# Key permutation by transposition, need-ordered loads, first features copied by ACT and row sums moved among DVE's waits, in an attention and mixture-of-experts kernel

### What does this kernel compute?

```python
f   = layernorm(x)
h   = tanh((ctx @ Ws)[:, None, :, :] + (f @ W)[:, :, None, :] + b)     # [8, 512, 77, 512]
rho = h @ w + (1 - mask) * -1e30
att = softmax(rho)
t   = att @ ctx
x   = x + tanh(t @ Wcw + bcw) * f + tanh(t @ Wcb + bcb)
g   = layernorm(x).reshape(4096, 512)
probs = softmax(g @ gate_w.T + gate_b)         # 8 experts, the best one is taken
slot  = position within the expert, capacity 640
y   = (relu(g @ w1[e] + b1[e]) @ w2[e] + b2[e]) * top_prob   # FF = 2048, per expert
x   = x + y
```

### What does the change do?

- The keys of each batch are put in order by a PE transposition whose identity operand is replaced by the permutation matrix, where a plain matmul did it.
- Ws is loaded ahead of x of batch 0 and of W. Five small loads (gate weights, b1, two biases, gate_b) leave ACT's DMA list for SP's, behind x of batch 2, and get a semaphore of their own; four stay.
- PE transposes batch 0's tokens in the middle of the key projection by Ws, and ACT splits them there; batch 1's are transposed ahead of the small gate-logit product of batch 0.
- ACT copies the projected features of batches 0 and 1 out of PSUM, DVE did; ACT normalises batch 3 after the first key group, not before it.
- DVE computes the row sums of batches 3 to 7 one batch at a time between other steps, and their means and inverse roots in one pass for all five; statistics of batches 1 and 2 come after the split of batch 0.
- The first tanh no longer waits for the statistics of all batches, and DVE no longer waits for the blanking of the dispatch buffer.
- b1 is transposed at the end of the attention loop, no longer in the prelude. Tiles of the prelude and the loop share memory in another arrangement.

```diff
--- before.py
+++ after.py
@@ -82,6 +82,7 @@
         gwT = sb("gwT", [P, DC, E])
         fold_e = sb("fold_e", [P, E])
         gb_row = sb("gb_row", [P, E])
+        b1rows = sb("b1rows", [E * NF, P])
         mask_i = sb("mask_i", [T, B], i32)
         maskf = sb("maskf", [T, B])
         active = sb("active", [T, B])
@@ -138,21 +139,20 @@
         ctx_sb = part(prelude, "ctx_sb", [T, B, D])
         W_sb = part(prelude, "W_sb", [P, DC, D])
         perm = part(prelude, "perm", [T, B, T])
+        ctxT = part(prelude, "ctxT", [P, DC, B, T])
+        gw_rows = part(prelude, "gw_rows", [E, D])
         gate_sel = part(prelude, "gate_sel", [P, 2, P])
         gate_rows = part(prelude, "gate_rows", [P, 2, HB_ * T])
-        ctxT = part(prelude, "ctxT", [P, DC, B, T])
-        b1rows = part(prelude, "b1rows", [E * NF, P])
-        gw_rows = part(prelude, "gw_rows", [E, D])
         blank = part(prelude, "blank", [P, PAY])
         prelude.close()
 
 
         h_ring = part(attention, "h_ring", [P, G, DC, S])
         rho_rows = part(attention, "rho_rows", [P, S])
+        featT1 = part(attention, "featT1", [P, DC, S])
         z = part(attention, "z", [P, NI, T])
         pw = part(attention, "pw", [P, 2, NI, T])
-        featT1 = part(attention, "featT1", [P, DC, S])
-        part(attention, "apart_from_prelude", [P, 3008])
+        part(attention, "apart_from_prelude", [P, 1496])
         logit_rows = part(attention, "logit_rows", [P, S])
 
 
@@ -204,7 +204,9 @@
         s_mask = sem("mask_loaded")
         s_ctx = [sem(f"keys_loaded_{hf}") for hf in (0, 1)]
         s_Ws = sem("key_projection_loaded")
-        s_ldw = sem("small_weights_loaded")
+        s_ldw = sem("key_side_columns_loaded")
+        s_ldl = sem("gate_rows_and_biases_loaded")
+        s_b1 = sem("b1_transposed")
         s_ldW = sem("W_loaded")
         s_x = [sem(f"x_loaded_{n}") for n in range(B)]
         s_blank = sem("slots_blanked")
@@ -316,10 +318,17 @@
             for hf in (0, 1):
                 some = slice(hf * HB_, (hf + 1) * HB_)
                 sp.dma_start(ctx_sb[:, some, :], ctx[some].rearrange("b t d -> t b d")).then_inc(s_ctx[hf], 16)
+            sp.dma_start(Ws_sb, Ws.rearrange("(c p) e -> p c e", p=P)).then_inc(s_Ws, 16)
             load_x(0)
             sp.dma_start(W_sb[:, :, :], W.rearrange("(c p) e -> p c e", p=P)).then_inc(s_ldW, 16)
-            sp.dma_start(Ws_sb, Ws.rearrange("(c p) e -> p c e", p=P)).then_inc(s_Ws, 16)
-            for n in range(1, B):
+            for n in range(1, 3):
+                load_x(n)
+            sp.dma_start(gw_rows[:, :], gate_w).then_inc(s_ldl, 16)
+            sp.dma_start(b1rows[:, :], b1.rearrange("e (f p) -> (e f) p", p=P)).then_inc(s_ldl, 16)
+            sp.dma_start(bc_col[:, 0:1], bcw.rearrange("(a o) -> a o", a=1).broadcast_to([P, 1])).then_inc(s_ldl, 16)
+            sp.dma_start(bc_col[:, 1:2], bcb.rearrange("(a o) -> a o", a=1).broadcast_to([P, 1])).then_inc(s_ldl, 16)
+            sp.dma_start(gb_row[:, :], gate_b.rearrange("(a o) -> a o", a=1).broadcast_to([P, E])).then_inc(s_ldl, 16)
+            for n in range(3, B):
                 load_x(n)
 
             def load_w1(e, i, k):
@@ -422,7 +431,7 @@
             pool.memset(blank[:, PAY - 1:PAY], BIG).then_inc(s_const, 1)
             pool.sem_inc(s_yfree, 1)
             pool.wait_ge(s_const, 17)
-            pool.wait_ge(s_ldw, 9 * 16)
+            pool.wait_ge(s_ldl, 5 * 16)
             pool.wait_ge(s_x[B - 1], 16)
             pool.dma_start(buf.rearrange("(s p) d -> p s d", p=P),
                            blank[:, None, :].broadcast_to([P, E * NS, PAY])).then_inc(s_blank, 16)
@@ -486,8 +495,6 @@
 
         @block.scalar
         def _(act):
-            act.dma_start(gw_rows[:, :], gate_w).then_inc(s_ldw, 16)
-            act.dma_start(b1rows[:, :], b1.rearrange("e (f p) -> (e f) p", p=P)).then_inc(s_ldw, 16)
             act.dma_start(w_col[:, :], w.rearrange("(c p) o -> p (c o)", p=P),
                           allow_slow_non_contiguous=True).then_inc(s_ldw, 16)
             act.dma_start(b_col[:, :], b.rearrange("o (c p) -> p (o c)", p=P),
@@ -496,9 +503,6 @@
                           allow_slow_non_contiguous=True).then_inc(s_ldw, 16)
             act.dma_start(wc_col[:, 1, :], Wcb.rearrange("o (c p) -> p (o c)", p=P),
                           allow_slow_non_contiguous=True).then_inc(s_ldw, 16)
-            act.dma_start(bc_col[:, 0:1], bcw.rearrange("(a o) -> a o", a=1).broadcast_to([P, 1])).then_inc(s_ldw, 16)
-            act.dma_start(bc_col[:, 1:2], bcb.rearrange("(a o) -> a o", a=1).broadcast_to([P, 1])).then_inc(s_ldw, 16)
-            act.dma_start(gb_row[:, :], gate_b.rearrange("(a o) -> a o", a=1).broadcast_to([P, E])).then_inc(s_ldw, 16)
 
             def x_highs(n):
 
@@ -531,23 +535,30 @@
                 act.activation(gate_rows[:, hf, :], bk[:, 0:HB_ * T], ACT.Copy).then_inc(s_preF, 1)
             act.wait_ge(s_ldW, 16)
             act.activation(W_high[:, :, :], W_sb[:, :, :], ACT.Copy).then_inc(s_Wsplit, 1)
-            act.wait_ge(s_ldw, 9 * 16)
+            act.wait_ge(s_ldw, 4 * 16)
             for c in range(DC):
                 for hf in (0, 1):
                     bk = filled()
                     act.activation(txtT[:, c, hf * HB_:(hf + 1) * HB_, 0:T],
                                    bk[:, 0:HB_ * T].rearrange("p (b t) -> p b t", b=HB_),
                                    ACT.Identity, bias=b_col[:, c:c + 1]).then_inc(s_preF, 1)
+                if c == DC // 2 - 1:
+                    x_highs(0)
             assert f == PRE_FILLS
             act.wait_ge(s_preF, PRE_FILLS)
-            x_highs(0)
+
+            def evac_f(n):
+
+                for c in range(DC):
+                    act.wait_ge(s_ffull, n * DC + c + 1)
+                    act.activation(featT[n % 2][:, c, :], bankA[c], ACT.Copy).then_inc(s_ffree, 1)
+
+            evac_f(0)
             act.wait_ge(s_Wsplit, 2)
             x_highs(1)
             act.wait_ge(s_lnx, 3)
             normalise(2)
-            normalise(3)
             act.wait_ge(s_ctl, 1)
-            act.wait_ge(s_lnx, B - 1)
 
             def key_groups(bb):
                 n = act.value_load(ctl[0:1, 0, bb:bb + 1], min_val=1, max_val=NG if bb < B - 1 else NG - APART)
@@ -565,7 +576,8 @@
                     ins.then_inc(s_h, 1)
 
             def keys(bb, n, k0):
-                act.wait_ge(s_ffree, DC * (bb + 1))
+                if bb > 1:
+                    act.wait_ge(s_ffree, DC * (bb + 1))
                 with act.Fori(0, n) as g:
                     if bb == B - 1:
                         some_keys(bb, k0, g + APART, range(G))
@@ -588,9 +600,16 @@
                 act.activation(lge[bb % 2][:, :, :], lgd[bb % 2][:, :, :], ACT.Exp).then_inc(s_lge, 1)
 
             n, k0 = key_groups(0)
+            act.wait_ge(s_ffree, DC)
             for bb in range(B - 2):
                 keys(bb, n, k0)
                 n, k0 = key_groups(bb + 1)
+                if bb == 0:
+                    evac_f(1)
+                    act.wait_ge(s_ffree, 2 * DC)
+                    act.wait_ge(s_lnx, 4)
+                    normalise(3)
+                    act.wait_ge(s_ldl, 5 * 16)
                 if 1 <= bb:
                     score_exp(bb - 1)
                 if 2 <= bb:
@@ -619,6 +638,7 @@
             gate_exp(B - 1)
 
             act.wait_ge(s_counts, B)
+            act.wait_ge(s_b1, 2)
             for q in range(PS.shape[1]):
                 ins = act.activation(PS[:, q, :].rearrange("p (a q) -> p a q", q=P),
                                      ones[:, None, :].broadcast_to([P, 512 // P, P]), ACT.Copy, scale=0.0)
@@ -778,12 +798,17 @@
                     chain.link(dve.scalar_tensor_tensor(y, t1, 1.5, y, ALU.add, ALU.mult))
                 return y, v
 
-            def moments(chain, batches):
-
-                for n in batches:
-                    dve.wait_ge(s_x[n], 16)
-                    for i in range(NI):
-                        ins = dve.bn_stats(ln_st[:, n, i, :], x_all[:, n, i, 0:D])
+            def row_sums(n):
+
+                dve.wait_ge(s_x[n], 16)
+                for i in range(NI):
+                    ins = dve.bn_stats(ln_st[:, n, i, :], x_all[:, n, i, 0:D])
+                return ins
+
+            def moments(chain, batches, summed=0):
+
+                for n in batches[summed:]:
+                    ins = row_sums(n)
                 chain.link(ins)
                 for n in batches:
                     for i in range(NI):
@@ -834,12 +859,11 @@
 
             moments(pre, [0])
             normalise(0)
-            moments(pre, [1])
             dve.wait_ge(s_Wsplit, 1)
             dve.tensor_tensor(W_low[:, :, :], W_sb[:, :, :], W_high[:, :, :].bitcast(fp32), ALU.subtract)\
                .then_inc(s_Wsplit, 1)
 
-            dve.wait_ge(s_ldw, 9 * 16)
+            dve.wait_ge(s_ldw, 4 * 16)
```

(44 more changed lines are left out.)

### What did one profiled run look like?

The page is one execution under the profiler, slowest core; times in us unless marked ns, Lnnn a source line. Parts: engine busy times, 40 slices in busy tenths (PEclk is TensorE's granted clock), DMA queues, the critical chain, the costliest instruction groups (busy, mean ns, idle before and its releaser), DMA issues.

```text
span 1202.5 us, 20184 instructions
## 1 busy us (share of the span) xinstructions
PE 1082.6 (90%) x5929; PEld 861.0 (72%) x5930; DVE 682.8 (57%) x1434; ACT 575.7 (48%) x923; POOL 108.4 (9%) x222
## 2 busy tenths in 40 slices
PE   6978898899786349999999999999999999999995
PEld 5755465466432137888889998889999999888994
DVE  6765163466164435567565445767445544576864
ACT  2227989868869424434433333443333333344541
POOL 0000001122034210001001000101000100010101
PEclk9999999999987659999999999999999999999998
DMA  9830000111013334235234223535222422253330
GB/s 306 302 139 1 0 36 1 71 71 71 0 71 136 122 105 156 74 105 174 84 105 151 70 70 101 196 114 180 70 70 70 166 70 70 92 195 119 131 123 22
DMA packets 79513, 126.51 MB, mean 105 GB/s; under 512 B 7766, under 2 KB 40662, under 8 KB 79474
## 3 DMA queue, kind: packets, MB, share of 16 engines
q1 hardware_dynamic: 68433, 99.92, 24.7%
q0 software_dynamic: 8336, 26.01, 5.9%
q10 hardware_dynamic: 2704, 0.10, 0.2%
HBM read 91.62 MB, written 37.90 MB: 108 GB/s over the span
## 4 chain that ended last, share of the span: by engine, by line
PE 56%; issue 3%; DVE 2%; DMA 2%; ACT 0%; POOL 0%; DVEq 0%; POOLq 0%; ACTq 0%; SPq 0%
PE PS L1375 29%; PE PS L1424 26%; DMA xin<-dispatched 1%; PE PS L1363 1%; DVE hh L1051 1%; DVE y_out L1094 1%; DVE xl L1071 0%; ACT relu_out L649 0%; POOL out_dram L480 0%; DVE y_out L1081 0%; DVE w2l L1042 0%; DMA dispatched<-x_all,slot_idx 0%; PE PS L1390 0%; DVE hx L1065 0%; POOL dispatched L469 0%
## 5 line engine op out<-in xcount | busy, mean ns | idle before, releaser
L649 ACT ACTIVATE relu_out<-PS,b1T 128x512 f32<-128x512 f32 (+1 forms) x256 | 137.3, 580 | 432.6 <-PE PS L1375 365.2
L563 ACT ACTIVATE h_ring<-featT,txtT 128x512 f32<-128x512 f32 x400 | 246.7, 708 | 41.8 <-PE PS L1286 30.4
L1375 PE MATMUL PS<-xh,w1h 128*128 (+2 forms) x704 | 235.0, 334 | 9.3 <-DVE xl L1071 5.3
L1375 PE MATMUL PS<-xh,w1l 128*128 (+2 forms) x704 | 234.4, 333 | 0.0
L1375 PE MATMUL PS<-xl,w1h 128*128 (+2 forms) x704 | 234.0, 332 | 0.0
L1051 DVE CAST hh<-relu_out 128x512 fp32r<-128x512 f32 x192 | 82.2, 428 | 250.8 <-ACT relu_out L649 250.8
L1424 PE MATMUL PS<-w2h,hh 128*128 128x512 f32 x506 | 203.1, 401 | 0.0
L1424 PE MATMUL PS<-w2l,hh 128*128 128x512 f32 x506 | 197.9, 391 | 0.0
L1424 PE MATMUL PS<-w2h,hl 128*128 128x512 f32 x506 | 197.6, 391 | 0.0
L1375 PEld LDWEIGHTS PS<-xh,w1h 128*128 128x128 f32 x704 | 133.6, 190 | 19.8 <-issue 12.5
L1375 PEld LDWEIGHTS PS<-xl,w1h 128*128 128x128 f32 x704 | 133.6, 190 | 6.7
(11 more groups left out here) (192 smaller groups left out, 1138.8 us busy)
## 6 DMA issues: line engine op xcount, KB each, us to landing
w1s<-in_L_ffn_w_dram SPq DMA_DIRECT2D x64, 512.0 KB, 4.3
w2s<-in_L_ffn_w_dram SPq DMA_DIRECT2D x64, 512.0 KB, 3.6
dispatched<-blank POOLq DMA_DIRECT2D x1, 10320.0 KB, 33.5
xin<-dispatched SPq DMA_DIRECT2D x7, 1290.0 KB, 7.6
x_all<-in_x_dram SPq DMA_DIRECT2D x8, 1024.0 KB, 15.8
out_dram<-x_all SPq DMA_DIRECT2D x8, 1024.0 KB, 4.8
b2wide<-in_L_ffn_b_dram SPq DMA_DIRECT2D x8, 256.0 KB, 8.0
xin<-dispatched SPq DMA_DIRECT2D x5, 258.0 KB, 3.9
```

The source lines that it names most:

```text
L563: ins = act.activation(h_ring[:, t, c, :], featT[bb % 2][:, c, :], ACT.Tanh, bias=txtT[:, c, bb, col])
L649: ins = act.activation(relu_out[:, f, cols], src, ACT.Relu, bias=b1T[:, ds(j * QF + f, 1)])
L1375: ins = pe.matmul(dst, wt[k][:, c, f * P:(f + 1) * P], xt[:, ds(e % 2, 1), c, a:z].rearrange("p k n -> p (k n)"), start=(c == 0 and m == 0 ...
```

### What were the times without the change?

| what | us |
|---|---|
| time, median of 3 runs (lowest to highest) | 1203.68 (1202.88 to 1204.52) |
| the profiled execution: its time, and its span in the trace | 1204.33, 1202.5 |
| PE, DVE, ACT, POOL busy in the span | 1082.6, 682.8, 575.7, 108.4 |
| first projection of tokens starts on PE | 48.26 |
| first tanh starts on ACT | 90.30 |
| first expert product's stage, roughly from | 430 |

### What was expected?

The chain of PE, DVE and ACT before the loop's first projection at 101.33 us sets the time; -10.8 to the first token projection, -7.8 to batch 2's transposition and 1.5 for the ring give -20.1, hence 1184, range 1178 to 1192.

### What happened to the run time?

New time over old: 0.9824, so faster.

The kernel after takes 1182.3 us in the median (1181.75 to 1184.76), the kernel before took 1203.28 in the same comparison: a ratio of 0.9824, with an interval of 0.981 to 0.9838, so 21.0 us less. The profiled execution took 1181.75 us with a span of 1180.0, against 1204.33 and 1202.5.

The account below looks back on a forecast made before the run.

Parts of the forecast that it names:

- The keys: Six batches' matmuls 10.52 us, about 14 for eight; transposed, 0.65 a batch with ACT's copy; some 9.7 us saved.
- The early tanh: Batch 0's tanh, waiting until 90.30, should start near 61; ring full when PE comes, worth 1.5 us before 101.33.
- ACT's freedom from DMA issue: Key stage: ACT freed earlier of DMA issue, counted with the faster transposed keys in the saving of some 9.7 us.
- Batch 0 transposed in the middle of the key projection, Ws loaded first: Before the first token projection: hides batch 0's split, PE's 2.1 us wait for DVE; loads behind Ws charged with 1.
- The 1 us charged for W and x landing later: Before the first token projection: W and x of batch 0 land behind Ws, charged as a loss of 1.
- From the first token projection to batch 2's transposition: Up to 93.05: row sums in gaps and copies on ACT leave some 37 us for 44.8, so -7.8.
- The 88.31: End of the last statistics before the change; feature copies on DVE and b1 still stand between it and 93.05.
- the prediction's 37 us for the stretch: First token projection to batch 2's transposition: PE's own work and short waits, some 37 us for 44.8.
- just in time: Ahead of batch 2's transposition: ACT's copy of batch 1's features follows the 9.91 of tanh and ends just in time.
- The rest shifts: Everything behind the loop's first projection at 101.33 us depends on it in a chain and moves with it; expert stage only shifts.
- b1's transposition at the loop's end is free: At the attention loop's end: b1's transposition fits a wait there.

### Why was the prediction right, and which terms were mis-sized?

The forecast was 1184, with 20.1 us less; measured were 1182.3 and 21.0 less. The main cause of the outcome is that the chain of work through PE is 23.8 us shorter where the loop's first projection begins (101.33 before, 77.51 after), and that the rest of the kernel only shifts. Of this, 11.7 us arise up to the first token projection, 9.2 of them because the keys are transposed and their loads come in time, which works only together. The other 12.1 arise behind it, above all because DVE works out the statistics of batches 3 to 7 in one pass: put back batch by batch, they lengthened this stretch by 10.6 us, and the kernel took 1193.45 us. The early tanh and the copies on ACT are needed for it as well.

The prediction named these causes. Its terms miss by 0.5 to 1.8 us each: they add up to 20.1 where 23.8 are found at the loop's first projection. That the total comes within 0.9 of the measured one is in part luck, for 1.4 us are lost again behind that point, and the medians differ by 1.5 less than the spans of the two profiled executions (22.5).

**The keys: forecast 9.7 us saved, found 9.2.** The prediction took 0.65 us a batch for transpositions with their copies; in the trace after eight batches take 5.24, which is that. That makes 8.8 of the 9.7 (14 less 5.2); the other 0.9, for ACT's freedom from DMA issue, it did not work out. It named that freedom as a condition, and the runs show how hard that condition is. The start of the first products of the transposed keys, in us:

| keys permuted by | DMA lists of before | DMA lists of after |
|---|---|---|
| plain matmul | 24.90 | 24.14 |
| transposition | 23.41 (all nine small loads waited for), 20.94 (only the four needed) | 15.70 |

The transposition by itself saves 1.49 us, the loads by themselves 0.76; both together save 9.20. Of these, 2.47 come from the semaphore that lets PE wait for four loads and not for nine (23.41 to 20.94), and 5.24 from the lists (20.94 to 15.70). With the transposition alone the kernel took 1203.22 us, 0.9993 of its time before, because PE, done early, waited 5.27 us for a load that it did not need then. With matmuls put back into the changed kernel it took 1193.55 us, with the old DMA lists 1186.96. The Trainium skill, in "DMA: Bandwidth & Descriptors", section "Issuing engines are not separate DMA queues", says that issuing from several engines saves only the sequencer's time to issue, usually small beside the transfer. The trace agrees that ACT gets this time back (its table load starts at 2.98 and not at 12.07), but here it was not small: the nine loads held ACT for 11.24 us, one of 0.5 KB alone for 3.91. In "TensorE: Matmul & The Clock Gate", section "Terms", the Trainium skill gives the transposition mode as four times as fast for fp32; here a matmul with the permutation takes 0.44 us (13.94 for 32) and one weight load of a transposition 0.13 (1.06 for 8), 3.3 times, and with the copies between them the stage is 2.7 times as fast.

**Batch 0 transposed in the middle of the key projection, Ws loaded first: forecast 2.1 less and 1 more, found 2.5 less.** From the first products of the keys to the first token projection it was 23.36 us and is 20.87. The wait of 2.11 for DVE's split is gone. The 1 us charged for W and x landing later is not seen: the stretch shrank by more than that wait. W landed by 19.45. The first half of the key projection took 9.07, 0.4 more than half of the 17.34 of before; whether W's arrival did that is not shown, since the same code took up to 10.55 us in other runs. No run tried the inner transposition by itself.

**From the first token projection to batch 2's transposition: forecast 7.8 less, found 9.6 less (44.79 to 35.21).** The cause was named rightly: DVE's statistics, one batch after another, with feature copies and b1 behind them. PE's wait of 4.62 for the logit rows is gone, and from the last product of the logit rows to batch 2's transposition it takes 1.22 less. With the statistics put back batch by batch, and all else as in the kernel after, the transposition came 11.4 us later. (The 88.31 that the prediction gives for the end of the statistics is the start of their last step, which ends 0.15 later; nothing hangs on it.) What the prediction did not count is PE's pace behind its waits. Batch 1's transposition, in the kernel before and then in the kernel after:

```profile
69.53 3.36 PE L1157 MATMUL PS<-ident,xn 128*128 128x128 f32 x16
```

```profile
50.35 1.97 PE L1177 MATMUL PS<-ident,xn 128*128 128x128 f32 x16
```

Before, it came behind those 4.62 us of idle time, at a granted clock of 0.76 (68 to 70 us) and 0.50 (70 to 72), so mostly at 1.2 GHz; now the clock is at 1.00. The first of the four chunks of batch 0's token projection took 4.41 us before, behind PE's wait of 2.11 for the split, at 0.64 and 0.51 (48 to 52 us); it takes 3.00 now, at 1.00. These two give back 2.8 us, more than the 1.8 by which the term was too small; the prediction's 37 us for the stretch is one figure, so what else in it was off cannot be told.

**The early tanh: forecast worth 1.5 us, mis-sized.** The prediction counted that the ring of keys is full when PE comes to it, and expected ACT's copy of batch 1's features, behind the 16 tanh, to end just in time. From batch 2's transposition to the loop's first projection it was 8.28 us and is 5.73. PE's first contractions of the ring there, in the kernel before:

```profile
96.89 2.76 PE L1286 MATMUL PS<-h_ring,wsel 128*4 128x512 f32 x24 [1.49 <-issue]
...
100.36 1.04 PE L1286 MATMUL PS<-h_ring,wsel 128*4 128x512 f32 x8 [0.71 <-ACT h_ring L563]
```

and in the kernel after:

```profile
73.96 3.62 PE L1304 MATMUL PS<-h_ring,wsel 128*4 128x512 f32 x32 [0.21 <-issue]
```

With the tanh early but the feature copies back on DVE the stretch took 7.35 us: PE no longer waited for the ring, but still stood idle for 1.44 ahead of it. So the full ring is worth some 0.9 us, and the other 1.6 come from the copies that left DVE, which the prediction did not price there. The copies on ACT ended 3.7 us ahead of batch 2's transposition (68.05 and 71.78), since the tanh began at 55.85 and not near 61. What this order can cost was not priced either: PE may not transpose batch 2 before the first of these copies, and with the tanh held back until the statistics were done PE stood idle for it for 8.44 us, and the kernel took 1191.62 us, 9.3 more (such differences are good to some 2 us, since the kernel before itself took up to 2.2 us more beside these runs). So with the copies on ACT the early tanh is a condition of the gain. With the copies back on DVE and the tanh early the kernel took 1186.77 us, 4.5 more. The effects of the statistics, the tanh and the copies are not to be added: each fills the same wait ahead of batch 2's transposition.

**The rest shifts: nearly.** Of 23.82 us at the loop's first projection 22.5 reach the end of the span. Between 125 and 130 us the kernel after loses 1.4 of its lead. The windows of the kernel before, then those of the kernel after for the same work, 23.8 earlier (length, busy us of PE, PEld, DVE, ACT and POOL, granted clock, DMA share, GB/s):

```profile
143.80:149.80 6.00, 3.88 (x34) 0.57 (x33) 0.00 (x0) 6.00 (x11) 0.00 (x0) 1.00 0.00 0
149.80:155.80 6.00, 6.00 (x34) 5.11 (x31) 4.94 (x15) 4.74 (x9) 0.00 (x0) 1.00 0.01 3
```

```profile
120.00:126.00 6.00, 3.86 (x32) 0.52 (x32) 0.00 (x0) 6.00 (x11) 0.00 (x0) 0.89 0.00 0
126.00:132.00 6.00, 6.00 (x32) 4.45 (x25) 3.66 (x9) 3.89 (x8) 0.00 (x0) 0.82 0.00 0
```

PE is as busy (3.88 and 3.86 of 6 us), but the granted clock is 0.89 and 0.82 for 1.00, so a part of these stretches ran at 1.2 and not 2.4 GHz. The timeline of the kernel after in that place:

```profile
122.56 1.04 PE L1304 MATMUL PS<-h_ring,wsel 128*4 128x512 f32 x8 [0.74 <-ACT h_ring L574]
...
125.00 1.89 PE L1304 MATMUL PS<-h_ring,wsel 128*4 128x512 f32 x8 [1.41 <-ACT h_ring L574]
```

Eight records of the same product take 1.89 us, not 1.04. PE had waited 0.74 and 1.41 us for ACT just before; in the kernel before it had waited 0.71 and 1.41 in the same place. Why the clock fell there and not 23.8 us later in the kernel before stays open.

**b1's transposition at the loop's end is free, as forecast.** The timeline of the kernel after there:

```profile
395.57 0.26 DVE L1043 COPY b1T<-PS 128x128 f32<-128x128 f32 x1
...
395.92 4.23 ACT L643 ACTIVATE PS<-ones 128x512 f32<-128x512 f32 x8 [3.52 <-DVE b1T L1043]
...
400.94 0.16 DVE L1046 COPY load_n<-run 1x8 f32<-1x8 f32 x1 [5.11 <-POOLq L474]
...
401.75 1.06 ACT L652 ACTIVATE w1h<-w1s 128x1024 fp32r<-128x1024 f32 x1 [1.60 <-DVE tiles_ctl L1050]
```

DVE copies b1 at 395.57, then has 5.11 us of wait for POOL's slots until 400.94. ACT waits for that copy, 0.6 us longer than for the counts before, but then still waits 1.60 for DVE.

Three smaller parts of the change were not tried by themselves: b1's move, batch 3's normalisation behind the first key group, and DVE's dropped wait for the blanking. The last cost nothing before, where DVE came to the copies behind that wait without idle time.

### What carries over to other kernels?

A stage ends with the last of several arrivals: shortening the work of one engine is worth nothing until the loads that end beside it come as early, so make a table of "ready by" for each input, and give loads that are needed at different times different semaphores. In an engine's in-order list, short dependent steps of many batches cost most when done one batch at a time ahead of a copy that another engine waits for: spread the independent part (row sums) over the waits, and do the dependent part once for all. When a copy is given to another engine, look at what stands ahead of it in that engine's list, since that work has now come into the chain.

### What did the hardware show that was not expected?

The issue of small loads by ACT was slow: nine loads held ACT from 0.80 to 12.04 us, four of them in the kernel after from 0.80 to 2.94. These four, of 2 KB each, landed one after another, 3.8, 7.5, 10.4 and 13.2 us after their issue, the last at 15.6; among the nine loads of the old lists the last of the four landed at 20.8. PE still waits 0.84 us for it in the kernel after.

PE ran at half pace where the granted clock of the windows showed 1.00: in the changed kernel with the tanh held back the key projection began, at 18.03, with records 0.51 us apart, later 0.26, with no wait between them, so at half the pace and then at the full one; ahead of it PE had transposed keys, waited 1.01 us for a load and multiplied for 2.23. That half pace lasted for some records only, and the same code took 9.07, 9.80, 9.86 and 10.55 us in four kernels that do not differ up to that place. So single marks of two traces can differ by 1.5 us for no reason in the program.
